# A graph layer on one core: the dense stage's loop over four groups per turn, four token buffers, and the rank products behind half of a product

## What was changed

`group_bodies` now puts `GU = 4` bodies into one loop turn. In the dense stage the loop runs 4 turns, for groups 5 to 20, and groups 21 to 24 are written out behind it; in the node stage it runs 5 turns for the same groups 3 to 22. `tok` and `idx` have four buffers, with four semaphores for the sends, so `tokens_3` and `places` of group g wait for the DMAs of group g-4. On PE the rank products stand behind `down(0)`. The other waits and operations are the same.

```diff
+GU = 4
@@ class Group
-        self.i, self.b, self.turn = 2 * k + off, off % 2, k + off // 2
+        self.i, self.b, self.turn = GU * k + off, off % 2, GU // 2 * k + off // 2
+        self.q, self.qturn = off % GU, k + off // GU
@@ def group_bodies
-    with eng.Fori(first // 2, (NGR - 3) // 2) as k:
-        body(Group(k, 1))
-        body(Group(k, 2))
-    for g in range(NGR - 2, NGR + extra):
-        body(Group((NGR - 3) // 2, g - (NGR - 3)))
+    turns = (NGR - 2 - first) // GU
+    with eng.Fori(0, turns) as k:
+        for u in range(GU):
+            body(Group(k, first + u))
+    for g in range(first + GU * turns, NGR + extra):
+        body(Group(0, g))
@@ def dense_phase
-        tok = sb("tok", [P, 2, 2, TW])
+        tok = sb("tok", [P, GU, 2, TW])
...
-        idx = sb("idx", [P, 2, 4], I32)
+        idx = sb("idx", [P, GU, 4], I32)
...
+        s_sent = [sem(f"tokens_out{b}") for b in range(GU)]
@@ def send
-                        out_offset=bass.IndirectOffsetOnAxis(ap=idx[:, m.b, 2 * k + t:2 * k + t + 1], axis=0),
-                        in_=tok[:, m.b, t, :], in_offset=None).then_inc(s_sent[m.b], 16)
+                        out_offset=bass.IndirectOffsetOnAxis(ap=idx[:, m.q, 2 * k + t:2 * k + t + 1], axis=0),
+                        in_=tok[:, m.q, t, :], in_offset=None).then_inc(s_sent[m.q], 16)
@@ def tokens_3
-                if g.within(2, NGR):
-                    dve.wait_ge(s_sent[g.b], 64 * g.turn)
-                normalised(g, TOKEN, r, tok[:, g.b, :, 0:D], S["tok"])
+                if g.within(GU, NGR):
+                    dve.wait_ge(s_sent[g.q], 64 * g.qturn)
+                normalised(g, TOKEN, r, tok[:, g.q, :, 0:D], S["tok"])
@@ def body (PE)
-                if old:
-                    ranks(g.plus(-2))
                 if here:
                     wait(pe, S["r2"], g.i)
                     for f in range(NF):
                         pe.wait_ge(S["gelu"], g.i * NF + f + 1)
                         down(0, (f,))
+                if old:
+                    ranks(g.plus(-2))
```

More of the change, by code:

```diff
@@ L1198, in dense_phase @@
         s_w, s_c = sem("weights_in"), sem("small_in")
-        s_s1, s_qm, s_x, s_sent = ([sem(f"{n}{b}") for b in range(2)]
-                                   for n in ("s1_in", "qm_in", "x_in", "tokens_out"))
+        s_s1, s_qm, s_x = ([sem(f"{n}{b}") for b in range(2)] for n in ("s1_in", "qm_in", "x_in"))
+        s_sent = [sem(f"tokens_out{b}") for b in range(GU)]
         s_spare = sem("spares_out")
@@ L1312, in body @@
                     pool.wait_ge(S["tok"], m.i + 1)
-                    pool.tensor_tensor(c.slots[:, ds(2 * m.i, 2), 0:D], r[:, :, :], tok[:, m.b, :, 0:D], ALU.add
+                    pool.tensor_tensor(c.slots[:, ds(2 * m.i, 2), 0:D], r[:, :, :], tok[:, m.q, :, 0:D], ALU.add
                                        ).then_inc(S["base"], 1)
@@ L1329, in _ @@
             group_bodies(pool, body, 3, 5)
-            for b in range(2):
-                pool.wait_ge(s_sent[b], 64 * ((NGR + 1 - b) // 2))
+            for b in range(GU):
+                pool.wait_ge(s_sent[b], 64 * ((NGR + GU - 1 - b) // GU))
         @block.vector
@@ L1477, in choose @@
                 dve.wait_ge(S["route_link"], cnt.at)
-                dve.tensor_scalar(tok[:, g.b, :, D], best[:, 0, :], -1.0, float(NE), ALU.mult, ALU.add)
-                dve.tensor_copy(tok[:, g.b, :, D + 1], xp.home[:, ds(2 * g.i, 2)])
+                dve.tensor_scalar(tok[:, g.q, :, D], best[:, 0, :], -1.0, float(NE), ALU.mult, ALU.add)
+                dve.tensor_copy(tok[:, g.q, :, D + 1], xp.home[:, ds(2 * g.i, 2)])
                 cnt.mark(dve.tensor_scalar(pm[:, 3, :], pm[:, 3, :], 1e-12, None, ALU.max))
@@ L1503, in places @@
                 cnt.chain(dve.tensor_reduce(placef[:, :, :], picked[:, :, :, :], AX, ALU.add))
-                if g.within(2, NGR):
-                    dve.wait_ge(s_sent[g.b], 64 * g.turn)
-                dve.tensor_copy(idx[:, g.b, :], placef[:, :, :].rearrange("p k t -> p (k t)")
+                if g.within(GU, NGR):
+                    dve.wait_ge(s_sent[g.q], 64 * g.qturn)
+                dve.tensor_copy(idx[:, g.q, :], placef[:, :, :].rearrange("p k t -> p (k t)")
                                 ).then_inc(S["place"], 1)
@@ L1640, in body @@
                         down(0, (f,))
+                if old:
+                    ranks(g.plus(-2))
                 if prv:
                     pe.wait_ge(S["tok"], m.i + 1)
-                    turn(pT[0], tok[:, m.b, :, :], "tokT_psum")
+                    turn(pT[0], tok[:, m.q, :, :], "tokT_psum")
                 if here:
```

## What the kernel has to compute

```python
xn = _layernorm(x)
# graph attention: q[dst] . k[src], a softmax over each target's edges, sum of a * v[src]
h  = _layernorm(xn + attention(xn, edges) + xn @ Wskip + bskip, ln1_g, ln1_b)
f  = gelu(h @ W1 + b1) @ W2 + b2                     # 256 -> 1024 -> 256
g  = _layernorm(h + f, ln2_g, ln2_b)
m  = _layernorm_gamma(linear_attention(xn) @ Wout)
x  = x + g + m
t  = _layernorm(x)
probs = softmax(t @ router_w.T); rw, re = top_k(probs, 2); rw = rw / sum(rw)
x  = x + t + sum_e combine[:, e] * (gelu(t @ w1[e] + b1[e]) @ w2[e] + b2[e])
```

## Baseline

| | us |
|---|---|
| median of 3 runs (2846.53 to 2848.39) | 2848.11 |
| the profiled execution | 2846.03 |
| its span, first to last instruction | 2844.3 |
| node stage, 0 to about 460 | 460 |
| edge stage, to about 1892 | 1432 |
| dense stage, to about 2462 | 570 |
| expert stage, to about 2784 | 322 |
| combination, to the end | 60 |

### One profiled run, no edit

One profiled execution on the slowest core, in us unless ns is written; L12 is line 12 of the kernel. 1 busy time (PEld: TensorE's weight loads), 2 busy tenths in 40 slices (PEclk: granted clock), 3 DMA queues, 4 the chain that ended last, 5 costly groups with the idle time before them and its releaser, 6 DMA issues. The chain is left out here.

```text
span 2844.3 us, 54491 instructions
## 1 busy us (share of the span) xinstructions
PE 2310.9 (81%) x10186; PEld 1657.3 (58%) x10187; DVE 1991.7 (70%) x6124; ACT 1471.8 (52%) x5376; POOL 1681.1 (59%) x1593
## 2 busy tenths in 40 slices
PE   7999956888888888888888888848999898388980
PEld 3555534555656665666666566537777777266660
DVE  4666535878888888888888888835777777344446
ACT  1222211777777788877778777743434343022220
POOL 2222106778887787878788787613667666344440
PEclk9999977999999999999999999979999999599995
DMA  3333204666666666666666666532121212133338
GB/s 107 102 103 104 73 23 127 172 171 169 171 170 171 171 169 171 170 171 168 171 169 170 170 170 170 147 109 89 58 70 57 70 56 67 48 91 97 99 88 278
DMA packets 322514, 364.48 MB, mean 128 GB/s; under 512 B 172294, under 2 KB 243842, under 8 KB 322374
## 3 DMA queue, kind: packets, MB, share of 16 engines
q0 software_dynamic: 230912, 263.32, 35.0%
q1 hardware_dynamic: 83447, 92.92, 10.6%
q10 hardware_dynamic: 8015, 6.92, 0.8%
HBM read 300.96 MB, written 60.89 MB: 127 GB/s over the span
## 5 line engine op out<-in xcount | busy, mean ns | idle before, releaser
L801 POOL DMA_INDIRECT e_kv<-kv_rows,e_idx x912 | 1115.9, 1224 | 324.4 <-issue 253.0
L970 ACT ACTIVATE e_wv<-e_kv,e_ex 125x65 f32<-125x65 f32 x3648 | 918.3, 341 | 0.0
L1049 PE MATMUL e_pa<-e_wv,e_oh 125*125 125x260 f32 x1824 | 532.5, 416 | 12.3 <-ACT e_wv L970 6.0
L1040 PE MATMUL e_pq<-slots,e_ohT 125*125 x1824 | 510.1, 405 | 0.9 <-DVE e_prod L834 0.9
L834 DVE TENSOR_TENSOR e_prod<-e_pq,e_kv 125x512 f32<-125x512 f32 x456 | 310.6, 681 | 207.3 <-issue 131.9
L1049 PEld LDWEIGHTS e_pa<-e_wv,e_oh 125*125 125x125 f32 x1824 | 317.9, 194 | 78.2 <-issue 11.5
L1040 PEld LDWEIGHTS e_pq<-slots,e_ohT 125*125 125x125 f32 x1824 | 327.8, 200 | 32.7 <-issue 1.4
L1031 PE MATMUL e_pt<-ident,e_oh 125*125 125x125 f32 x912 | 206.7, 311 | 144.1 <-DVE e_oh L821 140.6
L840 DVE TENSOR_REDUCE e_score<-e_prod 125x8 f32<-125x512 f32 x456 | 308.9, 677 | 5.7 <-issue 4.9
L1031 PEld LDWEIGHTS e_pt<-ident,e_oh 125*125 125x125 f32 x912 | 161.4, 200 | 236.5 <-issue 117.2
L978 ACT ACTIVATE e_ohT<-e_pt 125x250 f32<-125x250 f32 x456 | 169.5, 372 | 246.7 <-PE e_pq L1040 187.4
(11 more groups left out here) (280 smaller groups left out, 3573.4 us busy)
## 6 DMA issues: line engine op xcount, KB each, us to landing
e_kv<-kv_rows,e_idx POOLq DMA_INDIRECT x912, 4.5
m_tk<-token_rows SPq DMA_DIRECT2D x108, 126.0 KB
kv_rows<-n_kv SPq DMA_DIRECT2D x50, 252.0 KB
f_ya<-expert_rows SPq DMA_DIRECT2D x25, 448.0 KB
n_xt<-in_x_dram SPq DMA_DIRECT2D x25, 250.0 KB
skip_rows<-n_s SPq DMA_DIRECT2D x50, 125.0 KB
mixq_rows<-n_qm SPq DMA_DIRECT2D x50, 125.0 KB
d_s<-skip_rows SPq DMA_DIRECT2D x25, 250.0 KB
```

The lines of the kernel that those rows point to most:

```text
L801: pool.indirect_dma_start(out=kv[:, k.ring, s, j, :], out_offset=None, in_=kv_d[:, :], in_offset=bass.IndirectOffsetOnAxis(ap=idx[:, k.rin ...
L970: m = act.activation(w4[:, j, h, :], kv[:, k.ring, s, j, D + h * VH:D + (h + 1) * VH], ACT.Copy, scale=ex[:, k.ring, h, 2 * s + j:2 * s + ...
L1040: m = pe.matmul(pq[s % 2][0:P, j * D:(j + 1) * D], ohT[:, s % 2, j, :], c.slots[:, ds(n + 1, 1), 0:D].rearrange("p a d -> p (a d)"), start ...
L1049: m = pe.matmul(pa[s % 2][0:P, 0:SLOT], oh[:, k.ring, s, j, :], wv[:, k.place(s), j, :], start=j == 0, stop=j == 1)
```

## On the chip

The edit saved 1.5% of the run time.

The changed kernel takes 2804.67 us, median of 4 runs (2802.85 to 2809.82); the kernel before, run beside it, takes 2848.25 (2846.53 to 2849.96). The ratio is 0.985, 95% interval 0.9833 to 0.9867: faster, by 43.6 us. 35.2 were forecast. The profiled spans differ by 43.0 us (2844.3 and 2801.3).

The account below looks back on a forecast made before the run. The dense stage was taken to be bound by the chain POOL, token DMA, DVE, POOL. Buffers 43.5 plus last body 3.6 made 47.1 us, less 11.9 for back edges 35.2: 2813 us, range 2798 to 2832.

Parts of the forecast that it names:

- The closed chain of the earlier trace rows: Dense stage: POOL, token DMA, DVE, POOL, each waiting for the one before; 20.30 us in one body, 20.57 mean over 21 steps.
- Four buffers: Dense stage: the wait of `tokens_3` goes, the body falls from 20.57 to 18.5 us, 43.5 us over 21 bodies.
- Rank products: PE, dense stage: moving them alone gains nothing; needed with the buffers, as PE then needs 18.06 us per body, below 18.5.
- The tail: Last full body, dense stage: PE's 3.43 us wait for `hits` goes and the chain ends on POOL; 3.6 us gained.
- The back edge: DVE's longer dense loop waits for a code load at 3 taken back edges, 5.4 us each less 1.45 cover: 11.9 us lost.
- The cover of 1.45: DVE at the fed root: it arrives 1.05 us early today, 1.45 without its 0.4 us wait for PE at `d_r`.
- what would show it: Signs of being right, among them `hb` every 18.4 to 18.7 us and three DVE idle pieces of 3.5 to 5.5 us.
- the sign that was named for being wrong: Dense stage: a period of 19 us or more with DVE waiting for PE, or idle pieces inside a loop turn.
- the rival that the loop stays loaded: DVE's dense loop stays in instruction memory, no stall at the back edge, quiet DMA queues named in support: 2801; chance 0.17.
- Another chain first: Dense stage: another handover, or PE's low clock after back edges (1.7 us each), ends the gain at 19.2 per body: 2833; chance 0.15.
- It doesn't do what it says: Dense stage: the period stays near 20.2 us because another wait is just behind the token DMA: 2848; chance 0.04.
- slower: Dense loop: DVE waits for each of five loads in each of four turns, 79 us against 47.1 gained: 2880; chance 0.04.

## Review

### Why the prediction was right, and where a term was off

**The bound.** Shown. The closed chain of the earlier trace rows was the bound: with two buffers a step stays at 20.6 to 20.8 us whatever else is changed, and with four it falls.

**Four buffers.** 18.5 us per body were worked out from three pieces. Inside a loop turn without a jump it is 18.54, and the pieces (`hb` to the root, root to `tok`, `tok` to the next `hb`) are 10.14, 5.47 and 2.93 us there, as worked out. The five bodies outside the loop are shorter (18.26, 18.52, 18.27, 18.18, 18.17); the sum took 18.5 for these too, 1.1 us too much in all. The wait of `tokens_3` is gone, as forecast.

**Rank products.** Shown: nothing alone; behind the buffers about 11 us by the medians, 10.4 of them in the 21 steps. Their wait has moved to the turning of `tok`, 0.64 us on average where under 0.6 was said. That PE needs 18.06 was 0.2 too much (17.83 where PE is the bound).

**The tail.** 3.6 us were counted behind the last `hb`; 2844.3 - 2402.4 less 2801.3 - 2363.6 gives 4.2. The mechanism held: POOL's root starts at 2389.40, right behind the sends, and the time from the last `hb` to it fell from 29.4 to 25.8 us, the 3.6 counted. The other 0.6 lies behind it.

**The back edge.** This is the term that was mis-sized. The mechanism stands: three idle pieces before `d_r`, 76 and 77 us apart, an instruction packet in each, and none when DVE is written out. But each is 3.0 us, not 5.4, and below the 3.5 that "what would show it" asked for. The 5.4 was read from the right engine and the right kind of edge, but in a stage whose DMA engines were busy 0.65 of the time; with traffic added here the pieces were 5.8 to 6.1. The nearest row in length was not the nearest in load, and the prediction's own rival named the quiet queues without giving them a price. In the steps of `hb` the three turns that begin with a taken back edge cost 1.91, 3.23 and 1.29 us more than the first turn, 6.4 together; 11.9 were forecast. The cover of 1.45 held: the bodies with the jump are 1.90, 1.27 and 1.28 us longer than the first body of the first turn, so 1.3 to 1.7 us of each piece are hidden. The remaining 1.96 us of the second lie in the bodies behind the jump, where PE's clock was low. The sum put this at nothing, and only a rival counted it, at 1.7 after each back edge. There one body takes 20.46 us with DVE waiting 3.49 us for PE, the sign that was named for being wrong; it is a single body, not the period.

So of the 7.8 us between 35.2 and 43.0 in the span, 5.5 are the back edges, 0.6 the tail, 1.4 a first `hb` that came earlier (1970.5 and 1969.1), which the change doesn't explain and which is luck (it starts at 1967.9 to 1974.7 in the kernels of the experiments), and the rest the difference in the bodies.

**The rivals.** The time alone would have spoken for the rival that the loop stays loaded: 2804.67 is nearer to its 2801 than to 2813, and the range reached to it because of the doubt. The three pieces, which each kernel with four groups per turn in DVE's loop has, rule it out. The Trainium skill, page "Runtime: NRT & Kernel Launch", section "Instruction fetch mechanics", says that a taken branch to code no longer held forces a DMA fetch before execution goes on; the trace agrees, with 3.0 us in quiet queues and 5.8 to 6.1 in busy ones. By the size of 512 instructions alone, which the section states, a loop of 467 could stay; here it was loaded again at each jump. Another chain first: at 18.54 in a turn, no. The reason given against it misread the waits: DVE's wait for PE's `pffn` was up to 2.3 us, not 1.05; it shrank with PE's wait for `hits`. The forecast's own upper end was misadded as well: a stall of 5.5 and a period of 18.8 give 28.6 us of gain, 2819.5 and not 2823. It doesn't do what it says, and slower: no; DVE waits for one load per turn, though six packets are moved in a turn, by the DMA queues of the changed kernel from 2083 to 2159:

```profile
q14 instruction: 6, 0.05, 0.2%
```

### What to carry to other kernels

When several waits show about the same total, find the closed chain and ask which wait is a cause: here moving PE's wait alone gained nothing, and became worth 0.5% once the buffers had opened the chain in front of it. A loop body made longer can cost a code load per taken back edge; price it from an edge with the same DMA load if there is one, and look what the chain has as cover. Once the waits are gone, the loop itself and the place of GpSimd's DMA issues are next: the two together were worth another 0.6% here (0.985 to 0.9788).

### What was not expected of the hardware

The wait at a taken back edge grows with the DMA traffic of its moment: 2.94 to 3.20 us with a single packet moving, 5.76 to 6.08 with the engines a third busy. Code written out has instruction packets too, but DVE waits for none of them. And a loop costs in its body: with the same instructions, a step of 18.54 us inside a turn became 18.14 to 18.22 with all engines written out, and 18.16 to 18.33 with DVE alone.
